# A mixture of experts followed by a GRU: order of the head's last DMA issues on SyncE, the first tile's gate inputs and the loads of late tile 5

## The diff under test

The 17 DMA issues of `load_late(EARLY + 1)`, tile 5, move from just behind those of tile 4 to behind the store and all the loads of the first tile's gate inputs. Nothing else is altered.

```diff
@@ -438,7 +438,6 @@
                 sp.dma_start(x_of(t), x[:, t * TS:(t + 1) * TS, :]).then_inc(ld_late[t % 2], 16)
 
             load_late(EARLY)
-            load_late(EARLY + 1)
 
             def store_inputs(t, q):
 
@@ -461,6 +460,7 @@
             sp.wait_ge(xs_first, 16 * NG)
             for q in range(PIECES):
                 gate_rows(q, 1, xs_second)
+            load_late(EARLY + 1)
             sp.wait_ge(shared_ready, NSH)
             sp.wait_ge(we1_split, NE)
```

## The program it belongs to

```python
def _L0_cond_ref(x, t_emb, router_W, router_bias, w1, w3, w2, W1e, W2e):   # x: (8, 512, 256)
    ...
    shared = jax.nn.silu(xf @ w1) * (xf @ w3) @ w2
    s = jax.nn.sigmoid((jnp.concatenate([xf, tf], axis=-1) @ router_W).astype(jnp.float32))
    ...                                     # top 2 of 8 experts, shares from s
    h = jax.nn.gelu(jnp.einsum('nc,ech->enh', xf, W1e), approximate=False)
    y = jnp.einsum('enh,ehc->enc', h, W2e)
    routed = jnp.einsum('ne,enc->nc', combine, y)
    return ((shared + routed) / (N_SHARED + K)).reshape(Bb, Tt, C)

def _L1_cond_ref(X, h0, ...):
    Xz = jnp.einsum('btc,hc->tbh', X, Wxz) + bxz       # Xr, Xh alike: the gate inputs
    ...
    def step(H, xs):
        xz, xr, xh = xs
        Z = jax.nn.sigmoid(xz + H @ Whz.T + bhz)
        R = jax.nn.sigmoid(xr + H @ Whr.T + bhr)
        H_tilda = jnp.tanh(xh + R * H @ Whh.T + bhh)
        H_new = Z * H + (1.0 - Z) * H_tilda
        Y = H_new @ Whq.T + bhq
        return (H_new, Y)
    _, Ys = jax.lax.scan(step, h0, (Xz, Xr, Xh))        # 512 steps
    return jnp.transpose(Ys, (1, 0, 2))

x = x + _L0_cond_ref(x, cond_1024, ...)
x = x + _L1_cond_ref(x, cond_1024, ...)
```

## Where the time went without the edit

| what | before |
|---|---|
| time, median of 3 runs | 1290.28 us (1289.08 to 1291.34) |
| time of the profiled execution | 1290.28 us |
| its span | 1288.5 us |
| PE busy | 1256.2 us (97%) |
| DVE busy | 996.5 us (77%) |
| ACT busy | 805.9 us (63%) |
| chain that ended last | PE 89%, SPq 4%, DVE 4%, ACT 2%, issue 1%, DMA 1% |
| DMA | 51.37 MB, mean 40 GB/s |

### Profiler output for the unedited kernel

The page is one execution under the profiler, slowest core; times in us unless marked ns, Lnnn a source line. Parts: engine busy times, 40 slices in busy tenths (PEclk is TensorE's granted clock), DMA queues, the critical chain, the costliest instruction groups (busy, mean ns, idle before and its releaser), DMA issues.

```text
span 1288.5 us, 84982 instructions
## 1 busy us (share of the span) xinstructions
PE 1256.2 (97%) x35946; PEld 869.3 (67%) x35946; DVE 996.5 (77%) x6111; ACT 805.9 (63%) x4402; POOL 7.1 (1%) x25
## 2 busy tenths in 40 slices
PE   9899999999999999999999999999999999999887
PEld 8766676666677666667666667666667767666443
DVE  6477877888787878878888787788878787877765
ACT  4266666666666666666666666666666666666554
POOL 1000000000000000000000000000000000000000
PEclk9899999999999999999999999999999999999999
DMA  8201011110111111011110101111011111000110
GB/s 273 56 25 37 19 45 37 37 43 25 37 27 43 39 34 38 21 44 33 38 45 30 39 18 45 38 35 44 26 37 27 43 40 33 23 21 26 33 32 12
DMA packets 76187, 51.37 MB, mean 40 GB/s; under 512 B 40608, under 2 KB 73760, under 8 KB 75808
## 3 DMA queue, kind: packets, MB, share of 16 engines
q1 hardware_dynamic: 75128, 45.29, 13.5%
q10 hardware_dynamic: 680, 0.66, 0.2%
HBM read 29.13 MB, written 16.78 MB: 36 GB/s over the span
## 4 chain that ended last, share of the span: by engine, by line
PE 89%; SPq 4%; DVE 4%; ACT 2%; issue 1%; DMA 1%; DVEq 0%
PE dn_ps L1049 26%; PE up_ps L1076 24%; PE zc_bank L1211 21%; PE r_bank L1211 15%; PE aux L1049 2%; DVE terms L972 2%; SPq L436 1%; ACT t_h L682 1%; PE misc L1049 1%; DVE hist L975 1%; ACT t_r L662 1%; SPq L387 1%; DVE t_rT L950 0%; SPq L401 0%; DMA gru_raw<-gate_inputs_by_group 0%
## 5 line engine op out<-in xcount | busy, mean ns | idle before, releaser
L950 DVE STREAM_TRANSPOSE t_rT<-t_r 128x32 f32<-128x32 f32 x1024 | 156.1, 191 | 180.9 <-ACT t_r L662 172.6
L662 ACT ACTIVATE t_r<-r_bank 128x32 f32<-128x32 f32 x1024 | 146.3, 195 | 213.3 <-PE r_bank L1211 201.1
L682 ACT ACTIVATE t_h<-zc_bank 128x32 f32<-128x32 f32 x1024 | 146.1, 194 | 208.2 <-PE zc_bank L1211 208.2
L1049 PE MATMUL dn_ps<-we_sb,x_all 128*32 128x256 f32 (+1 forms) x5144 | 275.3, 329 | 0.0
L1211 PEld LDWEIGHTS zc_bank<-whT,rhT 128*8 128x8 f32 x8192 | 117.9, 87 | 184.0 <-DVE rhT L953 183.3
L1211 PE MATMUL r_bank<-whT,hist 128*8 128x64 f32 x8192 | 210.4, 220 | 22.0 <-DVE hist L975 13.7
L1211 PE MATMUL zc_bank<-whT,rhT 128*8 128x64 f32 x8192 | 210.8, 220 | 2.8 <-DVE rhT L953 0.3
L1211 PE MATMUL zc_bank<-whT,hist 128*8 128x64 f32 x8192 | 209.0, 219 | 0.6 <-issue 0.6
L1211 PEld LDWEIGHTS r_bank<-whT,hist 128*8 128x8 f32 x8192 | 117.8, 88 | 127.2 <-DVE hist L975 104.2
L972 DVE STREAM_TRANSPOSE terms<-t_h 128x32 f32<-128x32 f32 x1024 | 156.7, 192 | 39.6 <-ACT t_h L682 20.6
L1049 PEld LDWEIGHTS dn_ps<-we_sb,x_all 128*32 128x32 f32 x5144 | 138.4, 110 | 31.2 <-issue 0.5
(11 more groups left out here) (132 smaller groups left out, 1664.4 us busy)
## 6 DMA issues: line engine op xcount, KB each, us to landing
gate_inputs_by_group<-gru_raw SPq DMA_DIRECT2D x64, 192.0 KB, 2.1
gru_raw<-gate_inputs_by_group SPq DMA_DIRECT2D x256, 48.0 KB
xT_all<-in_x SPq DMA_DIRECT2D x448, 8.0 KB
x_all<-in_x SPq DMA_DIRECT2D x31, 128.0 KB
out<-gru_raw SPq DMA_DIRECT2D x31, 128.0 KB
x_all<-in_L_cond_W1e SPq DMA_DIRECT2D x4, 512.0 KB, 7.8
we_sb<-in_L_cond_W2e SPq DMA_DIRECT2D x4, 512.0 KB, 9.2
xT_all<-in_L_cond_w SPq DMA_DIRECT2D x2, 256.0 KB, 5.4
```

The costliest lines, as they stand in the source:

```text
L662: act.activation(t_r[:, i, :], r_ps[:, i * Q:(i + 1) * Q], ACT.Tanh, scale=0.5).then_inc(tr_ready, 1)
L682: act.activation(t_h[:, i, :], c_ps[:, i * Q:(i + 1) * Q], ACT.Tanh, scale=-1.0).then_inc(th_ready, 1)
L950: dve.transpose(t_rT[:, i, :], t_r[:, i, :]).then_inc(trT_done, 1)
L1049: done = pe.matmul(ps[Q * j:Q * (j + 1), col:col + cols], lhsT[:, Q * j:Q * (j + 1)], rhs, start=first, stop=last, tile_position=(0, Q * j ...
```

## Timing with the edit

Change in run time: -0.43%.

| what | before | after |
|---|---|---|
| time, median | 1290.28 us (1289.08 to 1291.34) | 1284.93 us (1284.02 to 1285.47) |
| ratio | | 0.9957, 95% interval 0.9945 to 0.997 |
| span of the profiled execution | 1288.5 us | 1283.1 us |
| first scan product on TensorE | 57.48 us | 52.07 us |

The medians are of five runs each. The kernel is 5.35 us faster, 0.4%; in us, the interval of the ratio is 3.9 to 7.1.

A forecast was written before the change was run, and what follows sets the result against it. The prediction took SyncE's queue, then the landings of store and last load, to bound the scan's start, and the scan to be one serial chain; 3.6 + 1.5 = 5.1 us gave 1285.2 us, range 1283.4 to 1287.5.

The forecast's parts named there:

- the mechanism: Head-to-scan hand-over: tile 5's 17 issues in SyncE's queue hold back the store; moving them takes them off the chain.
- The two terms of its sum: At the hand-over to the scan: 3.6 us from an earlier seed plus 1.5 us from the clock, 5.1 us together.
- the shorter wait: TensorE's wait before the scan: everything up to the seed moves forward 3.6 us, leaving an idle gap of some 1.2 us.
- the gain from the clock: Scan's first steps, 4.12 and 2.65 us: with the shorter idle gap the clock holds, worth 1.5 us.
- the prediction's upper limit of 4.8 us: Before the scan: TensorE's own head work ends at 52.66 us, so more than 4.8 us can't be won there.

The follow-up runs named there:

- the kernel with the 7.50 us: Kernel before, with all 17 loads of tile 5 moved between the store and the first gate-input loads: 1293.91 us against 1289.84, ratio 1.0033.

## Review

### Why the prediction was right, and where it was not

The prediction said 5.1 us faster, 1285.2 us; measured were 5.35 us, 1284.93 us. The direction, the mechanism and the size of the whole held. The two terms of its sum did not: the shorter wait was put 1.2 us too low, and the gain from the clock was taken for every run where only some runs have it. That the sum came within 0.3 us is luck in part, since the two errors go opposite ways.

**Main cause.** Before, SyncE issued the 17 loads of tile 5 from 40.43 to 49.51 us, while the first piece of the gate inputs was ready at 45.2 us and the second at 46.5 us. The store, the loads back and with them the scan's first step stood behind those issues, and TensorE idled 4.82 us. With the issues moved, the store goes out at 44.69 us, the idle time is gone, and the first scan product comes at 52.07 us instead of 57.48. The scan is one chain, so what is won at its start stays won. That it was the place in SyncE's queue is shown three ways: with the same loads issued by ScalarE in the same stretch the kernel took 1284.04 us; with half of them put back ahead of the store, inside SyncE's waiting time, 1284.53 us; with all of them between the store and the loads back, 1293.91 us; the kernel before took 1289.84 us in the same comparison.

**The gap, predicted 3.6 us, was worth the whole 4.8.** The prediction moved the old landings, 3.00 us for the store and 3.53 us for the last load, forward unchanged and left about 1.2 us of idle time. But the store then landed in 2.0 us, and the last of the four loads was back 3.2 us after its issue (48.28 to 51.45 us). The 3.0 us held time that depends on what is around the store: in the four traces with all of tile 5 right ahead of it, it landed in 3.0 to 3.1 us; in the three with tile 5 behind it, or with half of it ahead and a pause of 1.5 us between, in 2.0 us; and with tile 5 on ScalarE's queue in 2.2 us. In the trace of before, the 128 packets of tile 5's last load, 1024 bytes each, ran from 50.3 to 51.7 us, in among the store's, which began at 50.6 us. The two pieces of the store were also issued only 0.5 us apart in those four traces and 1.3 us apart in the others; how much of the 1.0 us is the load and how much the second piece, no run separates. So the gate inputs were back before TensorE had ended its own head work, and that work became the bound, as the prediction's upper limit of 4.8 us had it. Another 0.6 us of the 5.41 by which the first scan product came earlier is that TensorE's head work ended at 52.07 us in this execution and at 52.66 in the one before; part of it, 0.5 us, is already there at VectorE's addition (44.10 against 44.63 us). It looks like the execution and not the change: with half of tile 5 put back ahead of the store the addition came at 44.66 us and the first product at 52.67 us again, and that kernel was as fast, 1284.53 us.

**The clock, predicted 1.5 us, costs 2.0 us at the scan's start, but only in some runs.** In the profiled execution of before the clock stood at 0.50, the 1.2 GHz level, after the idle time, and the third step came 8.02 us after the first product; with TensorE kept busy through the idle time it came after 6.00 us, so 2.0 us hang on the clock there. The prediction gave its 1.5 us without working; its own rows, with steps of 4.12 and 2.65 us against 2.4 us each at the full clock, come to 2.0 us. The Trainium skill, page "TensorE: Matmul & The Clock Gate", section "What's actually happening", says that the throttled state is the default and that activity releases it; that agrees with these two traces. But the kernel so filled took 1290.06 us against 1289.60, ratio 1.0002 (0.9993 to 1.0011): at most 0.9 us of gain. The step that failed is to take what one execution showed for what every execution does. A second trace of the same kernel had an idle time of only 2.13 us, no fall of the clock at the scan, and nearly the same time, 1289.55 us. The mean granted clock of the untraced runs says how often it happens: of 26 runs of the kernel before, 7 show the 0.997 of the trace with the fall, and their median is 1291.0 us; 14 show 0.999 or 1.000, with a median of 1289.5 us. That mean doesn't say where in a run the clock fell, and the 1.5 us between the medians go with it without being shown to come from it: the eleven runs with the idle time filled have no such fall and still a median of 1290.06 us. An estimate of the clock's share in the gain is 2.0 x 7 / 26 = 0.5 us on average, or 0.9 us if the five runs at 0.998 had the fall too. The counts also say why filling the idle time won nothing that could be measured: only 2 of the 15 runs that it was compared with show 0.997 (3 more show 0.998), so 0.3 to 0.7 us were there to be won, inside the interval. In the kernel after, no run shows the fall: all five have 1.000.

**Where the surplus went.** In the two profiled executions the scan reached its third step 7.43 us earlier, and the spans differ by 5.36 us, because the 509 steps after it took 1217.1 us before and 1219.2 us after. The second trace of the kernel before took 1219.2 us too, with its scan starting at 56.65 us: a later start of the scan doesn't make it shorter. Step by step, 1.6 of the 2.1 us sit in five steps of the kernel after, the 16th, 313th, 337th, 457th and 479th, each 0.2 to 0.4 us longer than the same step before; the second trace of the kernel before is longer at other steps, by 1.0 us at the 466th. Two traces of one kernel differ by as much as before and after do, so the 2.1 us need no effect of the change.

**What stays open.** The two traces with the slow first steps are also the two with the shortest rest, 1217.1 us both; the six others have 1218.2 to 1220.3. Two cases don't tell chance from a link between them, and of the link no cause is known. The higher median of the seven runs at 0.997 speaks against the whole 2.0 us being given back. How often the kernel before lost the 2.0 us is read from the mean clock of its runs, not from traces: of its two traces one shows the fall. Finally, argued and not shown: before, a slow head hid behind SyncE's queue (with TensorE 1.9 us later the scan started no later), and in the kernel after it no longer can, which would take something off the gain in such executions; none of the five runs of the kernel after, all at 1.000, was one.

### What to carry to other kernels

An issuing queue is a resource in program order: put what the critical chain needs ahead of what is needed later, and look for the engine's own waiting time, where the other issues cost nothing (8 of them took 5.3 of the 6.3 us here). Bound a gain by the next work of the waiting engine, not by old landing times moved forward, since a landing time also holds what moved ahead of it or beside it. And a side effect seen in one trace, like the clock after an idle gap, should be weighed by how often it happens before it goes into a sum: a second trace tells, and so does the mean granted clock of every run.

### What the runs showed of the hardware that was not expected

- The same 192 KB store landed in 3.0 us right behind the loads of tile 5, the last of them 128 KB, on its own queue and with its second piece 0.5 us behind the first; in 2.2 us with the small ones of those loads on ScalarE's queue beside it, and in 2.0 us with tile 5 behind it, both with 1.3 us between the pieces.
- The granted clock near the scan's start is not the kernel's alone. Idle times of 4.82 and 7.50 us ended with the clock at 0.50 and cost 2.0 and 1.8 us over the first two steps; 2.13 us of idle in another execution cost nothing; and that execution had the low clock at 11 us instead, and TensorE's head ended 1.9 us later. By the mean granted clock, all six runs of the kernel with the 7.50 us had the fall, but of 26 further runs of the kernel before only 7 to 12.
- The same 509 steps of the scan differ by up to 3.2 us from trace to trace, by single stalls, most of them at changing steps. In the run with ScalarE's issues one such stall, TensorE idle for 1.45 us in the 242nd step, was followed by 3.4 us of low clock.
